# Graph attention with a mixture of experts on one core: the token stage on 128-row tiles of sums that stay in SBUF, mixing beside the gathers, gamma and beta folded into weights

### Which function is being tuned?

```python
edge_index = jnp.stack([src, dst])
xn = _layernorm(x, axis=-1)
x = x + gnn(xn, edge_index, W, a_l, a_r) + mix(xn[None], Wqkv, Wout, bout)[0]
x = x + ffn(_layernorm(x, axis=-1)[None], gamma, beta, Wr, br, W1, b1, W2, b2)[0]

# gnn: h = xn @ W in 4 heads of 64; softmax over the edges of each row of
#   leaky_relu(h_l[row] + h_r[col]); out[row] = sum of att * h[col]
# mix: q, k, v = xn @ Wqkv.T in 8 heads; k and v normalised over 64 features;
#   out = q @ (k.T @ v) / n, then @ Wout.T + bout
# ffn: xn = layernorm(x) * gamma + beta; logits = xn @ Wr + br
#   top 2 of 8 experts, softmax over the two;
#   y = sum over the two of w * (gelu(xn @ W1[e] + b1[e]) @ W2[e] + b2[e])
```

### What was edited?

The token stage works in 7 blocks of 7 tiles of 128 tokens, directly on `acc` in SBUF, which now lives until the end; x2 is written over the sums and read there by `combine`. The mixing matrix is formed at the start of `edge_loop`, and x plus the mixing result (`base_d`) is made there for one tile of 125 nodes in every 16 chunks of edges. `xf` has three buffers, is normalised by ScalarE, and holds no gamma and beta: `node_loop` scales the rows of W1 and Wr by gamma and adds beta times W1 (or Wr) to b1 (or br). `combine` works in 7 blocks of 7 tiles, with rows of 1 KB.

```diff
 # node_loop: SP
+            for e in range(NE):
+                sp.dma_start(w1r[:, e, :, :], g.w1[e].rearrange("(k p) h -> p k h", p=128)).then_inc(w1_in, 16)
...
+                    e = expert_at(o)
+                    if e is not None:
+                        sp.wait_ge(bias_row, e + 1)
+                        if e < NE:
+                            sp.dma_start(g.b1x_d[e:e + 1, :], brow[:, e * HID:(e + 1) * HID]).then_inc(w1_out, 16)
+                            sp.wait_ge(w1_scaled, 2 * e + 2)
+                            sp.dma_start(g.w1g_d[e].rearrange("(k p) h -> p k h", p=128), w1r[:, e, :, :]).then_inc(w1_out, 16)
 # node_loop: PE, ACT
+                for q in range(2):
+                    pe.matmul(BB[0:1, 0:n], bcol[:, q:q + 1], w[:, q, :], start=(q == 0), stop=False)
+                pe.matmul(BB[0:1, 0:n], g.ones[0:1, 0:1], row, start=False, stop=True).then_inc(bias_done, 1)
...
+                for q in range(2):
+                    w = w1r[:, e, q, :] if e < NE else g.wrs[:, q, :]
+                    act.activation(w, w, ACT.Copy, scale=gcol[:, q:q + 1]).then_inc(w1_scaled, 1)
 # edge_loop: SP (per batch of 32 chunks), DVE, PE (once in 16 chunks)
+                for u in range(2 * m - 4, 2 * m - 2):
+                    if u >= 0:
+                        tile_out(u)
+                for u in range(2 * m, min(2 * m + 2, NT)):
+                    tile_in(u)
...
-            sp.wait_ge(acc_done, NCH)
-            sp.dma_start(g.sums_d.rearrange("(t p) f -> p t f", p=128), g.acc[:, :, :]).then_inc(sums_out, 16)
-            sp.wait_ge(sums_out, 16)
...
+                v.tensor_tensor(xi[:, u % 6, :], xi[:, u % 6, :], MB[u % 2][0:TP, 0:D], ALU.add).then_inc(base_made, 1)
...
+                for q in range(2):
+                    pe.matmul(MB[u % 2][0:TP, 0:D], xt[:, u % 4, q, :], mixP[:, q, :], start=(q == 0), stop=False)
+                pe.matmul(MB[u % 2][0:TP, 0:D], g.ones[0:1, 0:TP], boutr[:, :], start=False, stop=True).then_inc(mixed_ready, 1)
 # token_loop: SP
+            for m in range(BLOCKS):
+                if m >= 2:
+                    sp.wait_ge(norm_ready, m - 1)
+                sp.dma_start(base[:, m % 2, :, :], g.base_d[m * T * 128:(m + 1) * T * 128, :].rearrange("(t p) f -> p t f", p=128)).then_inc(base_in[m % 2], 16)
 # token_loop: ACT
+            def normalise(m):
+                k = m % 3
+                act.wait_ge(norm_ready, m + 1)
+                if m >= 3:
+                    act.wait_ge(sent[k], 16 * 2 * T * (m // 3))
+                for c in range(T):
+                    act.activation(xf[:, k, c, 0:D].rearrange("p (h f) -> p h f", f=GF), row(m * T + c), ACT.Identity,
+                                   bias=shift[:, m % 2, c:c + 1], scale=r12[:, m % 2, c:c + 1]).then_inc(xf_ready, 1)
 # token_loop: DVE
+                x = heads(m)[:, :, 0:GF]
+                link(v.tensor_tensor(x, x, bc(rden[:, :, :].rearrange("p t h -> p (t h)").unsqueeze(2), [128, T * GH, GF]), ALU.mult))
+                v.wait_ge(base_in[k], 16 * (m // 2 + 1))
+                v.tensor_tensor(x, x, base[:, k, :, :].rearrange("p t (h f) -> p (t h) f", f=GF), ALU.add).then_inc(x2_ready, 1)
...
+            for m in range(1, BLOCKS):
+                residual(m)
+                choose(m - 1)
+                scales(m)
+                if m >= 4:
+                    v.wait_ge(xf_ready, (m - 1) * T + 1)
+                route(m - 1)
 # combine: SP, DVE
-                sp.dma_start(x2[:, m % 3, :], flat(g.x2_d, m)).then_inc(x2_in[m % 3], 16)
-                sp.dma_start(y1[:, m % 3, :], flat(g.ys_d[0:N, :], m)).then_inc(y1_in[m % 3], 16)
+                for p, c, r in pieces(m):
+                    sp.dma_start(y1[p, m % 3, c, :], rows(g.ys_d, r, p)).then_inc(y1_in[m % 3], 16)
...
+                x2 = g.acc[:, m * T:(m + 1) * T, :].rearrange("p t (h f) -> p (t h) f", f=HW)[:, :, 0:GF]
+                v.tensor_tensor(wide(o1[:, k, :, :]), wide(y1[:, k, :, :]), x2, ALU.add).then_inc(o1_ready, 1)
```

More of the change, by code:

```diff
@@ L648, in _ @@
                 keep(1, i)
+                if expert_at(i) is not None:
+                    bias(expert_at(i))
             heads(NT - 1)
@@ L767, in _ @@
                         locals_in(m + 1, hf)
-            sp.wait_ge(acc_done, NCH)
-            sp.dma_start(g.sums_d.rearrange("(t p) f -> p t f", p=128), g.acc[:, :, :]).then_inc(sums_out, 16)
-            sp.wait_ge(sums_out, 16)
+            for u in range(2 * NBAT - 4, NT):
+                tile_out(u)
+            for k in range(6):
+                sp.wait_ge(base_out[k], 16 * len(range(k, NT, 6)))
         @block.gpsimd
@@ L969, in _, with mixed @@
                             piece(m + 1, i - 20)
+                    if m >= 0 and c % 16 == 5 and c // 16 < NT:
+                        base(c // 16)
             for c in range(NCH - LAG, NCH):
                 add(c, buckets(c))
[L973 to L983, removed]
         @block.tensor
         def _(pe):
+            pe.wait_ge(dt_ready, 2)
+            for q in range(4):
+                m = pe.matmul((KB, TR)[q // 2][:, (q % 2) * D:(q % 2 + 1) * D], dT[:, q, :], g.woT[:, q, :], start=True, stop=True)
+                if q % 2:
+                    m.then_inc(a_done, 1)
+            pe.wait_ge(a_ready, 2)
+            for k in range(2):
+                for q in range(4):
+                    m = pe.matmul(HB[:, k * D:(k + 1) * D], g.wq[:, q, k * 128:(k + 1) * 128], mixA[:, q, :],
+                                  start=(q == 0), stop=(q == 3))
+            m.then_inc(p_done, 1)
+            pe.wait_ge(p_ready, 1)
+            pe.wait_ge(bout_in, 16)
             pe.wait_ge(split, 7)
             pe.wait_ge(bucket_in, 16)
+            def mixed(u):
+                pe.wait_ge(xt_in[u % 4], 16 * (u // 4 + 1))
+                if u >= 2:
+                    pe.wait_ge(base_made, u - 1)
+                for q in range(2):
+                    pe.matmul(MB[u % 2][0:TP, 0:D], xt[:, u % 4, q, :], mixP[:, q, :], start=(q == 0), stop=False)
+                pe.matmul(MB[u % 2][0:TP, 0:D], g.ones[0:1, 0:TP], boutr[:, :], start=False, stop=True).then_inc(mixed_ready, 1)
             def left(n):
@@ L1048, in _ @@
                             piece(m + 1, i - 20)
+                    if m >= 0 and c % 16 == 1 and c // 16 < NT:
+                        mixed(c // 16)
             gather_rows(NCH - 1)
[L1050 to L1060, removed]
         @block.scalar
@@ L1132, in token_loop @@
[L1132 to L1135, removed]
+        T = NB // BLOCKS
+        last_rows = N - (NB - 1) * 128
+        base = sb("tbase", [128, 2, T, D])
+        xf = sb("xf", [128, 3, T, XW])
+        token, w1 = sb("token", [128, NB]), sb("w1", [128, T])
+        valid = sb("valid", [128, 1])
+        den, rden = sb("den", [128, T, GH]), sb("rden", [128, T, GH])
@@ L1158, in token_loop, with heads @@
         b = g.bank
[L1159 to L1166, removed]
+        XB, LB, PB, RB = b[2:4], b[4], b[5], b[6]
+        def heads(m):
+            return g.acc[:, m * T:(m + 1) * T, :].rearrange("p t (h f) -> p (t h) f", f=HW)
@@ L1251, in _ @@
             pe.matmul(RB[:, 0:NE], g.ones[0:1, :], ebase[0:1, :], start=True, stop=True).then_inc(total_ready, 1)
-            def front(m, k, j, first):
-                pe.wait_ge(xts_in[k], 16 * (j + 1))
-                for c in range(TB):
-                    if not first:
-                        pe.wait_ge(mix_read, (m - 1) * TB + stored[c])
-                    pe.matmul(mixed(c), xTs[:, k, c, 0, :], g.mixP[:, 0, :], start=True, stop=False)
-                    pe.matmul(mixed(c), xTs[:, k, c, 1, :], g.mixP[:, 1, :], start=False, stop=True).then_inc(mix_ready, 1)
@@ L1283, in places, with turn, logits @@
-            def places(m, first):
+            def turn(i):
+                pe.wait_ge(xf_ready, i + 1)
+                if i >= 2:
+                    pe.wait_ge(xft_copied, i - 1)
+                m, c = i // T, i % T
+                for q in range(2):
+                    u = pe.transpose(XB[i % 2][:, q * 128:(q + 1) * 128], xf[:, m % 3, c, q * 128:(q + 1) * 128], g.ident)
+                u.then_inc(xft_ready, 1)
+            def logits(i):
+                m, c = i // T, i % T
+                pe.wait_ge(xft_copied, i + 1)
+                if c == 0 and m >= 1:
+                    pe.wait_ge(lg_read, m)
+                for q in range(2):
+                    u = pe.matmul(LB[:, c * NE:(c + 1) * NE], xfT[:, i % 2, q, :], g.wrs[:, q, :], start=(q == 0), stop=(q == 1))
+                u.then_inc(lg_ready, 1)
@@ L1285, in places @@
+            def places(m):
                 pe.wait_ge(both_ready, m + 1)
-                if not first:
+                if m >= 1:
                     pe.wait_ge(rank_read, m)
-                pe.matmul(PB[0:TP, 0:TB * NE], g.ltb[0:TP, 0:TP], both[:, :, :], start=True, stop=False)
-                for c in range(TB - 1):
```

(86 more changed lines are left out.)

428 lines of the change are left out of this document (200 added, 228 removed).

### Where does the old version spend its time?

The page is one execution under the profiler, slowest core; times in us unless marked ns, Lnnn a source line. Parts: engine busy times, 40 slices in busy tenths (PEclk is TensorE's granted clock), DMA queues, the critical chain, the costliest instruction groups (busy, mean ns, idle before and its releaser), DMA issues. The chain is left out here.

```text
span 2592.1 us, 39563 instructions
## 1 busy us (share of the span) xinstructions
PE 1762.3 (68%) x7294; PEld 1160.2 (45%) x7295; DVE 1581.1 (61%) x4382; ACT 983.2 (38%) x3423; POOL 1145.7 (44%) x1169
## 2 busy tenths in 40 slices
PE   5777868536778777777877776523344299999960
PEld 4444545324445444444544443323333166666640
DVE  5988878555666666666666665435555255555544
ACT  0344434325655656565556554301111022222210
POOL 0000000287777777777777774003434433333330
PEclk9899889856766776777677676766666599999985
DMA  2111111344445454544444456364443322222219
GB/s 62 50 49 43 49 37 49 101 133 124 136 128 143 123 140 122 143 130 134 130 135 139 125 143 64 110 197 133 131 127 102 114 64 61 65 63 64 65 53 383
DMA packets 171841, 282.64 MB, mean 109 GB/s; under 512 B 50615, under 2 KB 121908, under 8 KB 171431
## 3 DMA queue, kind: packets, MB, share of 16 engines
q0 software_dynamic: 63040, 147.33, 21.8%
q1 hardware_dynamic: 100807, 118.84, 14.8%
q10 hardware_dynamic: 7840, 14.79, 1.7%
HBM read 218.99 MB, written 61.76 MB: 108 GB/s over the span
## 5 line engine op out<-in xcount | busy, mean ns | idle before, releaser
L779 POOL DMA_INDIRECT all_store<-table_d,mix_colidx x832 | 842.4, 1012 | 749.5 <-DVE mix_colidx L787 496.3
L1037 PE MATMUL bank<-edge_spare 128*128 128x260 f32 x1664 | 682.3, 552 | 27.6 <-ACT edge_spare L1091 13.5
L1091 ACT ACTIVATE edge_spare<-all_store,edge_w 128x65 f32<-128x65 f32 x2496 | 620.8, 336 | 110.8 <-PE bank L1037 107.4
L937 DVE TENSOR_TENSOR acc_acc<-acc_acc,bank 128x260 f32 x832 | 350.3, 421 | 262.9 <-PE bank L1037 201.3
L1037 PEld LDWEIGHTS bank<-edge_spare 128*128 128x128 f32 x1664 | 401.1, 266 | 121.1 <-ACT edge_spare L1091 51.5
L1201 POOL DMA_INDIRECT xs_d<-token_xf,token_posi x100 | 126.1, 1261 | 316.4 <-issue 203.7
L1550 POOL DMA_INDIRECT ys_d<-expert_y,expert_goali x106 | 106.0, 1000 | 288.6 <-DVE expert_y L1664 284.1
L1000 PE MATMUL bank<-edge_hl,edge_spare 128*128 x832 | 116.1, 184 | 139.2 <-issue 133.9
L1578 PE MATMUL bank<-all_store,expert_xsT 128*128 x424 | 205.4, 607 | 1.1 <-ACT expert_xsT L1617 1.1
L1592 PE MATMUL bank<-all_store,expert_hT 128*128 x848 | 200.7, 379 | 0.6 <-DVE expert_hT L1649 0.6
L1000 PEld LDWEIGHTS bank<-edge_hl,edge_spare 128*128 128x128 bf16 x832 | 82.6, 99 | 250.6 <-issue 232.2
(11 more groups left out here) (266 smaller groups left out, 2461.8 us busy)
## 6 DMA issues: line engine op xcount, KB each, us to landing
expert_xs<-xs_d SPq DMA_DIRECT2D x106, 128.0 KB
all_store<-table_d,mix_colidx POOLq DMA_INDIRECT x832
mix_sort<-lrow_d SPq DMA_DIRECT2D x26, 512.0 KB, 4.4
edge_lbc<-lrow_d SPq DMA_DIRECT2D x26, 512.0 KB
all_store<-in_L_ffn_W ACTq DMA_DIRECT2D x16, 512.0 KB, 10.7
table_d<-node_tab SPq DMA_DIRECT2D x50, 128.9 KB
sums_d<-acc_acc SPq DMA_DIRECT2D x1, 6370.0 KB, 20.9
token_sums<-sums_d SPq DMA_DIRECT2D x10, 634.8 KB
```

The lines of the kernel that those rows point to most:

```text
L779: pool.indirect_dma_start(gat[:, c % RING, :], None, g.table_d, bass.IndirectOffsetOnAxis(ap=g.colidx[:, c:c + 1], axis=0)).then_inc(gathe ...
L937: v.tensor_tensor(a, a, AB[c % 4][:, 0:TW], ALU.add).then_inc(acc_done, 1)
L1037: pe.matmul(AB[c % 4][:, 0:TW], oh[:, (c // 4) % 2, c % 4, :], rhs[:, c % 6, :], start=True, stop=True).then_inc(agg_done, 1)
L1091: ins = act.activation(rhs[:, c % 6, h * HW:(h + 1) * HW], gat[:, c % RING, h * HW:(h + 1) * HW], ACT.Copy, scale=w[:, m % 2, j:j + 1])
```

### How long did it take before?

| what | value |
|---|---|
| median time of 3 runs | 2594.45 us (2585.52 to 2596.25) |
| profiled execution: time, span | 2593.85 us, 2592.1 us |
| busy PE, DVE, ACT, POOL | 68%, 61%, 38%, 44% of the span |
| last addition into `acc` (L937) begins, takes | 1658.15 us, 0.43 us |
| transfer of the sums to DRAM (6370 KB), issue to landing | 20.9 us |
| first transfer of the expert stage (L1543) begins | 2051.45 us |
| last y of the expert stage (L1664) begins | 2510.34 us |
| stretch 2530 to 2592 us: DMA share, GB/s | 0.93, 382 |
| stretch 120 to 440 us (node stage): PE, DVE, ACT busy | 244.85, 260.50, 137.49 us |

### What did the forecast say?

The prediction saw nothing at its throughput limit in the token stage before, and expected GpSimd's scatters to be the limit there after. Sum: 2594 - 165 (token stage) + 8 (node stage) - 5 (combining) = 2432 us, range 2395 to 2480.

### What happened to the run time?

Change in run time: -6.8%.

The changed kernel takes 2414.9 us (median of 4 runs, 2400.25 to 2420.88) against 2589.98 us for the kernel before in the same job (2580.93 to 2596.25). The ratio is 0.9318, with an interval from 0.9265 to 0.9371: 6.8% faster. The prediction was 2432 us, 2395 to 2480.

A forecast was written before the change was run, and what follows sets the result against it.

The forecast's parts named there:

- three buffers free GpSimd: Token stage: two xf buffers cost GpSimd about 13 us of waiting per block; with three, GpSimd was expected to be the limit.
- The limit by GpSimd: Token-stage scatters: 98 at 1.18 + 0.30 us are 145 us, plus 10 us of stalls; experts start near 1886, not 2051.
- 10 us of padding rows: Token stage: 10 us allowed for padding rows, besides scatters and stalls, before the experts start.
- The first scatter: Start of token stage: 6 us stage switch, 18 us first base tile, 32 us first block; first scatter near 1715.
- What was given back: Node stage: bias products and scaling of W1, where TensorE and VectorE are already busy, cost 8 us.
- 50 tiles of mixing products hide behind the gathers: Edge stage: paced by 832 gathers at 1.012 us plus 0.30 us, so the 50 mixing tiles hide there.
- Combining: Combine: a quarter fewer bytes but 1 KB pieces; 18750 packets at 61 ns need 71 us, 5 us gained.
- The forecast's way to a slower time: Edge stage: added transfers stretch each of 832 gathers by over 0.2 us, giving about 2600 us; chance of slower 0.02.

### Why was the prediction right, and which of its steps were not?

**Main cause.** The changed kernel is 6.8% faster (2414.9 against 2590.0 us, ratio 0.9265 to 0.9371) because its token stage is shorter: from the end of the last addition into `acc` to the first expert transfer it takes 198.3 us instead of 392.9. Of these 194.6 us, 130 lie between the first and the last scatter (134.9 us instead of 265.0), where GpSimd's waits for positions fell from 112.6 us to none; 66 lie ahead of the first scatter (44.5 us instead of 110.6), where the sums no longer go to DRAM and back. Runs show the cause of 79 us of this, two chains of waits; the rest is read from the traces. The forecast was 2432 us, likeliest, and the range 2395 to 2480 holds the result.

**What held the blocks before: two chains, not one.** The prediction said that two buffers of `xf` chain scatter, normalisation, logits and routing in series, and that three buffers free GpSimd. The waits were the right ones, but the third buffer is not what freed GpSimd: with two buffers the changed kernel takes 2414.7 us, the same time, and its waits add to 7.0 us. (What a third buffer alone would do in the kernel before was not tried.) In the kernel before, VectorE normalised block m, which waits for the scatters of block m-2, ahead of routing block m-1, so that the two buffers did the work of one. Beside it stood a second chain of nearly the same length, from the store of x2 over the reads of x, sums and transposed x to the mixing product. Turning VectorE's order (routing ahead of normalising) and TensorE's (ranks ahead of the next mixing products) in the kernel before gained 26.7 us, leaving out its reads after the first two blocks gained 23.6, and both together 79.2. No run separates what the reads cost by their place in the chain from what they cost by their traffic. The change removes both: the sums and x2 stay in SBUF, `base_d` is the only input read, and ScalarE normalises, so VectorE waits for no scatter to land before it routes.

**What is left of the 195 us.** With both chains gone the kernel before needed 199.7 us from first to last scatter and 96.7 ahead of the first: this much those runs explain. The rest, 199.7 to 134.9 and 96.7 to 44.5, was not tried by itself; blocks of 7 tiles instead of 5 and normalising on ScalarE are in it. By the traces GpSimd's remaining waits fell from 38.4 us to none, and the distance from one scatter to the next, waits apart, from 1.63 to 1.39 us.

**The limit by GpSimd was right, its price a little high.** The forecast was 98 scatters at 1.18 + 0.30 us, with 10 us of stalls: 155 us. (Its terms, with the first scatter at 1715 and 10 us of padding rows, put the expert stage at 1880 us; it went on with 1886.) Most scatters of the changed kernel take 0.96 us and some near 2.5; the mean distance was 1.39 us and there were no stalls, so it took 134.9 us.

**The first scatter came sooner than forecast**, 44.5 us after the last addition (56 were forecast: 6 for the switch, 18 for the first base tile, 32 for the block). The switch took 1.2 us, the base tile was there 7.4 us later, and the block took 35.9. The kernel before needed 22.1 us to the switch (its store of the sums took 20.9 us to land), 45.3 until the first sums were back, and 43.2 for the block. In the 35.9 us are 12.44 of a wait that the forecast did not have: ScalarE issued 16 weight transfers from 1685.20 to 1708.76 us before it took the first square root. It did so in the kernel before too, where nothing waited for it. The Trainium skill says in "DMA: Bandwidth & Descriptors", section "Issuing engines are not separate DMA queues", that issuing from several engines saves only sequencer time, "which is usually small relative to the DMA itself". In this trace that holds for most of the single issues, 1.5 us on average and 5.59 at most, against some 10.5 us from issue to landing; but the sixteen add up to 23.6 us, and a computation stood behind them all.

**What was given back was mis-sized: 8 us forecast, 25.4 measured** in the two profiled executions. In four variants of the kernel before that leave these stages as they are, the last addition ended 5 to 9 us sooner than in its own profile, so the price may be 31 to 35 us. Of the 25.4 us 11.9 lie ahead of the first gather, whose start VectorE sets. No run left the scaling of the weights out; by the traces VectorE's waits for ScalarE, which now also scales the weights, grew there by 12.1 us (total us, times, longest; the kernel before and then the changed one):

```profile
DVE mix_sort L450 <- ACT mix_sort L593: 41.8, 14, 4.8
...
DVE node_kvr L463 <- ACT node_kstd L626: 26.0, 25, 2.3
```

```profile
DVE edges_sort L477 <- ACT edges_sort L633: 50.5, 14, 5.1
...
DVE node_kvr L490 <- ACT node_kstd L666: 29.4, 31, 2.3
```

The other 13.5 are in the edge stage, where the forecast said that 50 tiles of mixing products hide behind the gathers. They did not hide wholly. The gathers set the pace before (ScalarE waited for them 26 times, 251.1 us), but the margin was small: with the products it waited for TensorE 277.4 us instead of 107.4, and the work left after the last gather grew from 65.7 to 79.5 us. With the products left out and their transfers kept the changed kernel needs 63.1 us there, so the cause is the computing. In the medians, 2414.9 against 2402.8 us, the intervals overlap, so this size rests on the traces.

**Combining gained nothing: -5 forecast, +1.9 measured.** The forecast put 18750 packets of 1 KB at 61 ns, 71 us over 16 engines, hardly less than before. The price was too high and the reason another: from 2350 us to the end of the span the DMA engines were busy 0.81 of the time, which comes to some 48 ns a packet, or 56 us. Combining moves a quarter less, and in rows of 1 KB it moves 392 GB/s at its fullest (2380 to 2390 us), against 421 with rows of 5000 bytes in the kernel before (2540 to 2570 us); but it is not full all the time. VectorE stands idle 11.71 us before the last block, whose transfers are issued after a memset that itself comes after the block before, and from 2400 to 2410 us the DMA engines are busy 0.49 of the time. What this gap costs was not tried.

**The forecast's way to a slower time did not happen.** It needed each of 832 gathers to be stretched by over 0.2 us by the added transfers. They took 1007 ns on average, 1012 before, and stayed 0.30 us apart.

Put together by the traces: -194.6 in the token stage, +25.4 ahead of it, -5.5 in the expert stage and +1.9 behind it make -172.8 us, the difference of the spans. The forecast had -165, +8, 0 and -5, or -162: the gain was 30 us larger and the price 17 us larger, and expert stage and combining together came within 2 us of what was put down for them. So the closeness of the sum is in part luck: a gain and a price, both put too low, offset each other, and a shorter expert stage made up for the combining. Why the expert stage is 5.5 us shorter was not tried; with two buffers, which leave that stage as it is, it took 457.3 us, so most of it may be the spread of single executions.

### What carries over to other kernels?

Before a wait at every block is put down to too few buffers, look at what stands ahead of the late instruction in its engine's program: a wait that stands ahead of work already possible can make two buffers act as one. When the likely cause is taken away and only a third of the expected gain comes (26 of some 75 us here), look for a second chain of equal length and take both away in one run: here 27 and 24 us alone were 79 us together. Work put beside a paced stage is not free merely because another engine sets the pace: read how long the other engines wait for the pacer, and whether they still do so at every batch afterwards.

### What did the runs show of the hardware?

- ScalarE computed nothing while it issued transfers that stood ahead in its program: 16 of them took 23.6 us (0.46 to 5.59 us each), and VectorE waited 12.44 us for the computation behind them. In the kernel before 16 took 36.9 us.
- Indirect scatters of 128 rows do not have one price: 0.96 us for most, but 2.46 and 1.74 us for the first two after a pause; and the one at 1743.43 took 2.50 us though nothing was waited for. What these have in common was not looked into.
- The row of such a scatter is not its end: one ended at 1812.95 us, and its landing released VectorE at 1820.11.
- Keeping x2 in SBUF spared a quarter of the bytes in combining, and the stretch became no shorter: in it rows of 1 KB moved at 392 GB/s at most, rows of 5000 bytes at 421, at a busy share of the DMA engines near 1 in both.
